# Choosing the experts from logits of rows that are not yet normalised, and normalising the rows after they are gathered

**Profiler page.** How to read it: one execution, slowest core, us unless ns; L and a number is a source line. 1 busy time by engine, 2 the same in 40 slices (tenths; PEclk the granted TensorE clock), 3 DMA queues, 4 the chain that set the end, 5 groups by cost and what they waited for, 6 DMA issues and landing times. The chain is left out here.

```text
span 544.9 us, 11270 instructions
## 1 busy us (share of the span) xinstructions
PE 508.1 (93%) x3577; PEld 479.6 (88%) x3577; DVE 319.9 (59%) x910; ACT 250.0 (46%) x597; POOL 263.1 (48%) x309
## 2 busy tenths in 40 slices
PE   6998875899999999999999999999999999999990
PEld 5876653589999999999999999999999999999990
DVE  5578978846565475556656555664665557553340
ACT  2788954234453454344444434543445345433330
POOL 6588654070364535554454544555546445453332
PEclk9999995599999999999999999999999999999996
DMA  7646333144434245223431452244243422322221
GB/s 221 232 135 185 131 128 130 40 120 140 109 80 106 38 118 135 42 51 112 126 61 34 116 126 53 42 127 116 47 118 75 109 38 46 55 40 28 30 24 20
DMA packets 41777, 50.18 MB, mean 92 GB/s; under 512 B 6167, under 2 KB 37495, under 8 KB 41743
## 3 DMA queue, kind: packets, MB, share of 16 engines
q0 software_dynamic: 14944, 18.05, 18.8%
q1 hardware_dynamic: 25439, 31.18, 17.4%
q10 hardware_dynamic: 1360, 0.53, 0.4%
HBM read 32.14 MB, written 17.59 MB: 91 GB/s over the span
## 5 line engine op out<-in xcount | busy, mean ns | idle before, releaser
L532 POOL DMA_INDIRECT out_dram<-y_out,unit_token x72 | 118.4, 1644 | 196.4 <-DMA out_dram<-y_out,unit_token 93.4
L669 ACT ACTIVATE h_f<-bank,b1T 128x384 f32<-128x384 f32 (+1 forms) x192 | 106.9, 559 | 180.8 <-PE bank L1302 178.9
L1039 DVE CAST h_hi<-h_f 128x384 fp32r<-128x384 f32 (+1 forms) x192 | 70.1, 365 | 163.0 <-ACT h_f L669 160.9
L1319 PE MATMUL bank<-w_hi,h_hi 128*128 128x256 f32 (+1 forms) x576 | 164.4, 285 | 0.1
L1321 PE MATMUL bank<-w_hi,h_lo 128*128 128x256 f32 (+1 forms) x576 | 162.3, 282 | 0.0
L1320 PE MATMUL bank<-w_lo,h_hi 128*128 128x256 f32 (+1 forms) x576 | 162.2, 282 | 0.0
L1298 PE MATMUL bank<-in_hi,w_hi 128*128 128x384 f32 (+1 forms) x384 | 125.6, 327 | 0.2
L1302 PE MATMUL bank<-in_lo,w_hi 128*128 128x384 f32 (+1 forms) x384 | 125.3, 326 | 0.0
L1299 PE MATMUL bank<-in_hi,w_lo 128*128 128x384 f32 (+1 forms) x384 | 125.3, 326 | 0.0
L1320 PEld LDWEIGHTS bank<-w_lo,h_hi 128*128 128x128 f32 (+1 forms) x576 | 104.7, 182 | 0.7
L1319 PEld LDWEIGHTS bank<-w_hi,h_hi 128*128 128x128 f32 (+1 forms) x576 | 104.5, 181 | 0.8 <-DVE h_lo L1044 0.3
(11 more groups left out here) (162 smaller groups left out, 546.5 us busy)
## 6 DMA issues: line engine op xcount, KB each, us to landing
w_raw<-in_L_ffn_W_dram SPq DMA_DIRECT2D x16, 1024.0 KB, 5.3
rows_scratch<-rows SPq DMA_DIRECT2D x8, 528.0 KB
out_dram<-x SPq DMA_DIRECT2D x16, 256.0 KB
x_sb<-in_x_dram SPq DMA_DIRECT2D x15, 256.0 KB, 3.6
out_dram<-y_out,unit_token POOLq DMA_INDIRECT x72, 3.9
b_wide<-in_L_ffn_b_dram SPq DMA_DIRECT2D x8, 128.0 KB, 3.2
gathered<-rows_scratch,unit_token POOLq DMA_INDIRECT x63, 2.9
wq_sb<-in_L_xattn_Wq_dram ACTq DMA_DIRECT2D x1, 256.0 KB, 3.6
```

The source lines that it names most:

```text
L532: pool.indirect_dma_start(out[:, :], bass.IndirectOffsetOnAxis(ap=unit_token[0:n_rows, u, j:j + 1], axis=0), y_out[0:n_rows, j, :], None, ...
L669: act.activation(h_f32[:, chunk % 3, 0:N], ps_up[chunk % 3][:, 0:N], ACT.Gelu, bias=cols(b1T, HC * e + c, 1)).then_inc(gelu_made, 1)
L1039: dve.tensor_copy(h_hi[u % 2][:, c, 0:N], h_f32[:, chunk % 3, 0:N]).then_inc(h_hi_made, 1)
L1319: pe.matmul(to, hi, w2_hi[par][:, c, :], start=(c == 0), stop=False)
```

**Starting point.**

| engine | busy in the span | 20 to 90 us (part 1) | 90 to 110 us (last routing) | 120 to 160 us (part 3) |
|---|---|---|---|---|
| PE | 508.1 us (93%) | 57.79 of 70 | 14.38 of 20 | 40.00 of 40 |
| DVE | 319.9 us (59%) | 57.59 of 70 | 16.91 of 20 | 26.13 of 40 |
| ACT | 250.0 us (46%) | 54.99 of 70 | 5.94 of 20 | 20.00 of 40 |
| POOL | 263.1 us (48%) | 48.15 of 70 | 3.05 of 20 | 13.51 of 40 |

**Task.**

```python
# x: (4, 1024, 256), ctx: (4, 64, 192), 8 experts of width 1024, 2 experts per token
x = x + xattn(layernorm(x), ctx, Wq, bq, Wk, bk, Wv, bv)      # one head, softmax over 64 keys
x = x + ffn(layernorm(x), Wg, W1, b1, W2, b2)

def ffn(x, ...):
    xf = x.reshape(T, D)                                      # T = 4096, D = 256
    gates = softmax(xf @ Wg.T)
    topw, topi = top_k(gates, 2)
    C = int(round(2 * T * 1.05 / 8))                          # capacity: 1075 slots of an expert
    # first choices of all tokens are placed before second choices; who comes after C is dropped
    buf = zeros(E, C + 1, D).at[e_ord, pos].add(xf[tok_ord])[:, :C]
    h = gelu(einsum('ecd,edh->ech', buf, W1) + b1, approximate=False)
    y = einsum('ech,ehd->ecd', h, W2) + b2
    # every token's row gets the sum of its experts' rows, each times its gate
```

**Change tried.** The experts are chosen from `gsub`, the raw logits less their maximum, since a row's positive factor changes no order; the factor is applied by POOL in `scale_logits` afterwards, for the gates alone. This takes routing two steps sooner in the pipeline, which is two steps shorter. x1 rows are stored raw, with two more columns that hold the shift and the factor of the LayerNorm; ACT applies them to each gathered tile in `normalise` (72 in all), and the instructions that wrote normalised `rows` in part 1, one of POOL and one of ACT a step, are gone. The ring of x1 grows from 4 to 8 pairs. The second tile of a pair has its variance from a Square on ACT and its mean from a matmul column, no more from DVE's batch-norm statistics. Routing constants and two ACT instructions are made ahead of the loop, `gathered` is cleared by DVE and not by POOL, the first expert's weights are split in the last 8 steps. PE places a chunk ahead of the attention matmuls of its step, and has 20 more filler matmuls (`keep_warm`) behind the loop. In part 3, scalings and bias additions stand one to two chunks sooner.

```diff
-    STEPS = PAIRS + 6
-    RR = 6
-    X1 = 4
+    STEPS = PAIRS + 4
+    X1 = 8
...
+        squares2 = tmp("squares2", [P, 2, D], BF16)
...
-            batch, rest = divmod(s - lag - 5, 2)
+            batch, rest = divmod(s - lag - 4, 2)
             return batch if rest == 0 and 1 <= batch <= TILES // 4 else None
 
         def routing_due(s, lag):
 
-            chunk, rest = divmod(s - 10 - lag, CH // 2)
+            chunk, rest = divmod(s - 8 - lag, CH // 2)
             return chunk if rest == 0 and 0 <= chunk < CHUNKS - 1 else None
-
-        def stored(p):
-
-            return rows_stored[p % RR // 2], 16 * (p // RR + 1)
...
+                sp.wait_ge(shift2_made, 2 * batch)
+                first = 2 * (batch - 1) % X1
+                sp.dma_start(rows_batches[batch - 1], x1[:, first:first + 2].rearrange("p n t d -> p (n t) d")).then_inc(rows_stored[first // 2], 16)
...
-                if batch_due(pair + 4, 1) is not None:
-                    store_rows(batch_due(pair + 4, 1))
+                if batch_due(pair + 4, 3) is not None:
+                    store_rows(batch_due(pair + 4, 3))
...
-            const(pool.memset(gathered[:], 0.0))
...
+            for part in (2, 0, 1, 3, 4, 5, 6, 7, 8):
+                routing_constants(part)
+
             def step1(s):
-                if s < 9:
-                    routing_constants(s)
...
-                    pool.wait_ge(rows1_made, p)
+                    pool.wait_ge(ssq2_made, p + 1)
                     pool.tensor_scalar(var2[:, r], mv2[:, r, :, 1], 1.0, EPS, ALU.mult, ALU.add)
-                    pool.tensor_scalar(nmean2[:, r], mv2[:, r, :, 0], -1.0, 0.0, ALU.mult, ALU.add).then_inc(var2_made, 1)
+                    pool.tensor_scalar(nmean2[:, r], x1[:, p % X1, :, ROW], float(D) ** 0.5, 0.0, ALU.mult, ALU.add).then_inc(var2_made, 1)
                     pool.wait_ge(var2_made, p + 1)
-                    pool.tensor_tensor(rstd2[:, r], var2[:, r], minus_half[:], ALU.pow).then_inc(rstd2_made, 1)
+                    pool.tensor_tensor(x1[:, p % X1, :, XW], var2[:, r], minus_half[:], ALU.pow).then_inc(rstd2_made, 1)
                     pool.wait_ge(rstd2_made, p + 1)
-                    pool.tensor_tensor(shift2[:, r], nmean2[:, r], rstd2[:, r], ALU.mult).then_inc(shift2_made, 1)
-                    pool.wait_ge(shift2_made, p + 1)
-
-
-                    pool.wait_ge(*stored(p))
-                    pool.tensor_scalar(rows[:, p % RR, 0], x1[:, p % X1, 0], rstd2[:, r, 0:1], shift2[:, r, 0:1], ALU.mult, ALU.add).then_inc(rows0_made, 1)
+                    pool.tensor_tensor(x1[:, p % X1, :, ROW], nmean2[:, r], x1[:, p % X1, :, XW], ALU.mult).then_inc(shift2_made, 1)
+                if batch_due(s, 0) is not None:
+                    scale_logits(batch_due(s, 0))
+
+            def scale_logits(batch):
+
+                first, cut = 2 * (batch - 1) % X1, slice(4 * (batch - 1), 4 * batch)
+                pool.wait_ge(gsub_made, batch)
+                pool.wait_ge(rstd2_made, 2 * batch)
+                pool.tensor_tensor(glog[:, cut].rearrange("p (n t) e -> p n t e", t=2), gsub[:, cut].rearrange("p (n t) e -> p n t e", t=2),
+                                   x1[:, first:first + 2, :, XW:RW].to_broadcast([P, 2, 2, E]), ALU.mult).then_inc(glog_made, 1)
 
             for s in range(STEPS):
                 step1(s)
+            scale_logits(TILES // 4)
...
+            act.wait_ge(routing_consts, 1)
+            for k in range(TOP_K):
+                act.activation(iota_slot[:, k], iota_odd[:], ACT.Copy, scale=(0.5 / P, -0.5 / P)[k]).then_inc(iota_scaled, 1)
...
-                if due(s, 5):
-
-                    p = s - 5
-                    act.wait_ge(shift2_made, p + 1)
-                    act.wait_ge(*stored(p))
-                    act.activation(rows[:, p % RR, 1], x1[:, p % X1, 1], ACT.Identity, scale=rstd2[:, p % 2, 1:2], bias=shift2[:, p % 2, 1:2]).then_inc(rows1_made, 1)
-                if 4 <= s < 4 + TOP_K:
-                    act.wait_ge(routing_consts, 4)
-                    act.activation(iota_slot[:, s - 4], iota_odd[:], ACT.Copy, scale=(0.5 / P, -0.5 / P)[s - 4]).then_inc(iota_scaled, 1)
-                if batch_due(s, 0) is not None:
-                    gate_exp(batch_due(s, 0))
+                if due(s, 4):
+                    p = s - 4
+                    act.wait_ge(x1_made, p + 1)
+                    if p > 1:
+                        act.wait_ge(var2_made, p - 1)
+                    act.activation(squares2[:, p % 2], x1[:, p % X1, 1, 0:D], ACT.Square, scale=float(D) ** -0.5, bias=x1[:, p % X1, 1, ROW:XW], accum_out=mv2[:, p % 2, 1, 1:2]).then_inc(ssq2_made, 1)
+                if batch_due(s, 1) is not None:
+                    gate_exp(batch_due(s, 1))
                 if routing_due(s, 1) is not None:
                     copy_counts(routing_due(s, 1))
                 for k in range(TOP_K):
                     if routing_due(s, 3 + k) is not None:
                         token_rows(routing_due(s, 3 + k), k)
-                if 8 <= s < 16:
-                    if s == 8:
+                if s >= STEPS - 8:
+                    i = s - (STEPS - 8)
+                    if i == 0:
                         act.wait_ge(w1_in, 16)
-                    if s == 12:
+                    if i == 4:
                         act.wait_ge(w2_in, 16)
-                    (w1_high, w2_high)[s // 4 - 2](0, 0, s % 4)
+                    (w1_high, w2_high)[i // 4](0, 0, i % 4)
...
+            def normalise(it, u, j):
+
+                ring, m = u % 3, tile_rows(u, j)
+                act.wait_ge(rows_in[ring], 16 * UT * (2 * it + u // 3 + (ring > 0)))
+                act.sem_inc(act_waits, 1)
+                act.activation(gathered[0:m, ring, j, 0:D], gathered[0:m, ring, j, 0:D], ACT.Identity, scale=gathered[0:m, ring, j, XW:RW], bias=gathered[0:m, ring, j, ROW:XW]).then_inc(rows_normed, 1)
...
+            for j in range(UT):
+                act.wait_ge(first_in[j], 16)
+                act.activation(gathered[:, 0, j, 0:D], gathered[:, 0, j, 0:D], ACT.Identity, scale=gathered[:, 0, j, XW:RW], bias=gathered[:, 0, j, ROW:XW]).then_inc(rows_normed, 1)
             input_high(0, 0)
             for c in range(HC):
                 if c == HC // 2:
                     input_high(0, 1)
                 gelu(0, 0, c)
+                if c < UT:
+                    normalise(0, 1, c)
...
+                    if 0 < c <= UT and (not last or u + 2 < BODY):
+                        normalise(it, u + 2, c - 1)
...
-                    if c == 4:
+                    if c == 2:
                         scale(it, u, 0)
                     if c == 5 and (not last or u + 2 < BODY):
                         input_high(it, u + 2)
-                    if c == 7:
+                    if c == 5:
...
+            dve.memset(gathered[:], 0.0).then_inc(gathered_zeroed, 1)
...
-                then(dve.scalar_tensor_tensor(out=by_row(rest, c0, c1), in0=hot[:, c0:c1, 0].rearrange("p c t e -> p c (t e)"), scalar=-2.0, in1=by_row(gexp, c0, c1), op0=ALU.mult, op1=ALU.add))
+                then(dve.scalar_tensor_tensor(out=by_row(rest, c0, c1), in0=hot[:, c0:c1, 0].rearrange("p c t e -> p c (t e)"), scalar=-3.0e38, in1=by_row(gsub, c0, c1), op0=ALU.mult, op1=ALU.add))
...
-                    if p >= X1:
-                        dve.wait_ge(rows0_made, p - X1 + 2)
-                        dve.wait_ge(rows1_made, p - X1 + 2)
+                    dve.wait_ge(rows_stored[p % X1 // 2], 16 * (p // X1 + 1))
                     for t in range(2):
-                        ins = dve.scalar_tensor_tensor(out=x1[:, p % X1, t], in0=ps_att[t][:, 0:ROW], scalar=pinv[:, r, t:t + 1],
-                                                       in1=x_sb[:, p % XR, t, 0:ROW], op0=ALU.mult, op1=ALU.add)
+                        ins = dve.scalar_tensor_tensor(out=x1[:, p % X1, t, 0:XW], in0=ps_att[t][:, 0:XW], scalar=pinv[:, r, t:t + 1],
+                                                       in1=x_sb[:, p % XR, t], op0=ALU.mult, op1=ALU.add)
...
-                    for t in range(2):
-                        ins = dve.bn_stats(stat2[:, p % 2, t], x1[:, p % X1, t, 0:D])
-                    ins.then_inc(stats2_made, 1)
+                    dve.bn_stats(stat2[:, p % 2, 0], x1[:, p % X1, 0, 0:D]).then_inc(stats2_made, 1)
...
-                batch, gated = batch_due(s, 0), batch_due(s, 1)
+                batch, gated = batch_due(s, 0), batch_due(s, 3)
                 if batch is not None:
 
-                    dve.wait_ge(rows0_made, 2 * batch + 1)
-                    dve.wait_ge(rows1_made, 2 * batch + 1)
+                    dve.wait_ge(x1_made, 2 * batch)
...
-                    for t in range(2):
-                        ins = dve.bn_aggr(mv2[:, p % 2, t], stat2[:, p % 2, t])
-                    ins.then_inc(mv2_made, 1)
+                    dve.bn_aggr(mv2[:, p % 2, 0], stat2[:, p % 2, 0]).then_inc(mv2_made, 1)
...
```

(101 more changed lines are left out.)

11 lines of the change are left out of this document (4 added, 7 removed).

**Effect.** Run time went up by 7.3%.

The changed kernel took 589.52 us (median of 4 runs, 584.21 to 593.36) against 547.54 us before: the ratio is 1.0727, with a 95% interval from 1.0652 to 1.0801. It is 42 us slower, where 540.5 us had been forecast. Sums of waits read from the profiled run are somewhat large for the median.

What follows compares the result with a forecast made beforehand. Part 1's pipeline and routing, DVE busiest, bound the kernel to about 115 us, then gapless PE matmuls. 9 us sooner in front, less 2 us at the seam and nothing in the steady state, gave 540.5 us, between 534 and 545.5.

Steps and rivals of the forecast that it cites:

- ACT's new work in part 3: Part 3's steady state: ACT takes 66 more instructions of 0.6 us, 40 us, and PE should see none of it.
- a unit ahead: Part 3's steady state: ACT's results are wanted one unit before use, so its added 40 us should not reach PE.
- the rival: Part 3: normalisations waiting for gathers stop PE 0.5 us in each of 24 units, 12 us, about 552 us; chance slower 0.06.
- The gain in the front part: First 115 us, part 1 and routing: shorter DVE work, place matmul wait and last choice, 9 us sooner in sum.
- an earlier last x1: Part 1's pipeline: 5 us of DVE's 8 us saving and 2 of its 3.8 us wait for the place matmul.
- from there to the choice: Pipeline's end: last choice, 7.8 us behind the last x1, needs only maximum and difference; 2 us counted.
- DVE's statistics: Part 1: DVE loses one of two statistics and aggregations a pair, 9 us by records, nearer 8; 5 us counted.
- The cost at the seam: Start of part 3: first gathered tiles wait for ACT, unit 0 0.7 us later, unit 1 some 1.2 us; cost 2 us.

**Why the prediction was wrong.**

**The main cause.** The prediction held that ACT's new work in part 3, the normalisation of each gathered tile (some 40 us), would not touch PE, since ACT was half idle and its results are wanted a unit ahead. The load was judged rightly and the order wrongly. With instructions of the same size on a tile that needs no gather (the gathered rows then stay unnormalised, and PE itself waits for the gather) the kernel took 540.0 us; with only the wait for the gather and no normalisation it took 562.0 us; with both, as changed, 589.5 us. ACT worked off its queue in order: while it stood at a normalisation whose gather was not in, its gelus, weight splits and scalings stood too. PE waited 36.1 us at the transposes for it. With a unit's three gathers issued in a row at the start of the step, and ACT's instructions as changed, ACT had no wait for a gather, PE waited 1.9 us, and the kernel took 542.5 us.

**What failed is "a unit ahead".** The gather is issued a unit ahead of its transposes, in chunks: the last of the three comes from POOL behind the scatter of the unit's second tile, near the end of a step of eight chunks, and the transposes stand in the middle of the next step. In the changed kernel PE came to the transposes 7.4 to 8.9 us behind the start of that gather, in the kernel before 4.9 to 6.4 us; this was enough while only PE waited for it. The change put three instructions of ACT in between, the first behind chunk 1, and each waits for all three gathers. ACT reached the first 2.7 us behind the start of the gather in the stop shown (144.48 against 141.79 us), while a gather lands in 2.9 us in the median. That spent the whole margin: even with the loads out of the way ACT had 19 waits for gathers, of 0.9 us in the mean (16.6 us), and the kernel took 550.05 us.

**Why the gather is late.** The prediction took no account of the transfers beside it. At the end of two steps in three SP issues a 1 MB load of the next expert's weights. In the changed kernel each followed the last gather of a unit by 0.5 to 0.8 us. One followed it by 0.66 us, and the gather was in only 6.53 us after its start; with the loads held back by part of a step it took 3.23 us, and the kernel 550.05 us for 589.52 us. Twelve waits of 2.85 to 4.79 us stand at the twelve loads. Gathers met loads in the kernel before too, but otherwise, as here (L348 load, L495 gather, L1283 transposes of that kernel):

```profile
196.42 0.37 SPq L348 DMA_DIRECT2D w_raw<-in_L_ffn_W_dram  x1
...
198.46 1.00 POOL L495 DMA_INDIRECT gathered<-rows_scratch,unit_token  x1 [0.30 <-issue]
...
203.49 0.76 PE L1283 MATMUL bank<-ident,gathered 128*128 128x128 f32 x5
```

There the last gather was issued 2.0 to 2.6 us behind each of the twelve loads, and by the landing events of the trace it was in 3.7 to 5.5 us after its start, for 2.9 us in the median of all gathers. The one at 198.46 us took 4.91 us, 0.12 us less than PE took to come to it. In the changed kernel the twelve beside the loads took 5.4 to 7.6 us. It was the scalings, moved up, that let POOL scatter and then gather sooner, ahead of the load: with scalings and bias additions in their old places the gathers were again 1.9 to 2.3 us behind the loads and landed in 3.7 to 5.7 us. But late gathers alone stopped nobody: with ACT's instructions on the tile that needs no gather they took 5.3 to 7.3 us, and PE never waited. The Trainium skill, page "DMA: Bandwidth & Descriptors", section "Queues, rings and completion order", has every DMA engine take turns between the queues that it has work for, a packet at a time, so that a gather and a load share the engines; the traces agree in that the gather took 3.30 us more beside the load. They don't show the turns themselves.

**The size of the rival.** The strongest way to a slower kernel was named rightly (normalisations that wait for gathers and stop PE) and priced at 0.5 us in each of 24 units, 12 us, 552 us in all, with a chance of 6% for a slower kernel. The trace shows 17 waits of PE of up to 3.9 us, 36.1 us in all. Two terms were missing from the price. One is the chain behind the wait: after the gather was in, 4.33 us of ACT's and DVE's instructions stood ahead of the third normalisation's end, among them a scaling that the same change had moved up. With the scalings and bias additions in their old places that chain was 2.91 us and the kernel took 575.6 us, although ACT then waited 71.3 us for gathers and not 48.3 us. The other is PE's clock. Part 3 grew from 415.1 us (first product at 115.6, start of the last at 530.7 us) to 465.6 us (112.8 to 578.4 us), which is 50.5 us, 14.4 us more than PE waited. Stretches of the changed kernel around the stop at 149 to 153 us, and behind the stops at 171 to 175 and 232 to 234 us, with the busy time and count of PE, PE's weight loads, DVE, ACT and POOL, then the granted clock, the share of the DMA engines and GB/s:

```profile
142.00:146.00 4.00, 4.00 (x34) 4.00 (x33) 2.06 (x6) 1.32 (x3) 2.50 (x3) 1.00 0.84 211
...
150.00:154.00 4.00, 1.22 (x7) 1.23 (x7) 2.63 (x8) 2.67 (x6) 1.33 (x1) 0.79 0.00 0
154.00:156.00 2.00, 2.00 (x12) 2.00 (x11) 0.50 (x2) 0.00 (x0) 1.34 (x2) 0.57 0.57 62
156.00:158.00 2.00, 2.00 (x18) 2.00 (x17) 0.38 (x2) 0.93 (x3) 0.00 (x0) 1.00 0.27 71
...
176.00:178.00 2.00, 2.00 (x17) 2.00 (x16) 0.00 (x0) 0.21 (x1) 1.28 (x2) 1.00 0.56 65
...
234.00:236.00 2.00, 2.00 (x13) 2.00 (x12) 0.82 (x2) 0.00 (x0) 1.70 (x2) 0.55 0.14 6
```

Behind the stop the clock was granted at 0.57 for two microseconds, mostly the lower level of 1.2 GHz, and matmuls that run 0.12 us apart came 0.21 us apart. The kernel before had 1.00 in every 4 us from 120 to 520 us; the changed one was below that in 16 of the 95 stretches of 4 us from 120 to 500 us. One less the granted clock, times 4 us and summed over the 16, gives 15 us; this is an estimate, and an upper one, as part of those stretches was idle, but it is of the size of the 14.4 us. The length of a stop didn't decide alone: of the twelve stops of PE of 1.78 to 3.91 us nine were followed by the lower clock, also two of 2.0 us, and one of 3.36 us (at 171 us) wasn't. With the wait alone, and stops of up to 2.4 us, two stretches of 100 were low. The page "TensorE: Matmul & The Clock Gate" of the Trainium skill, section "HAM oscillation — how this bites in real kernels", tells the same story of a kernel whose waits for transfers made the clock fall again and again; this trace agrees in that the clock fell behind nine stops and came back each time.

**The gain in the front part.** The prediction summed 9 us: 7 us for an earlier last x1 and 2 us from there to the choice. The token table came 4.27 us sooner, and part 3's first product 2.75 us. The last x1 came 2.43 us sooner, and not 7 us: the routing of the chunk before, which used to stand behind it on DVE, now stands ahead for the most part, and so most of the 8 to 9 us of DVE's statistics that the change removes didn't come through. How much each held back was not separated. From x1 to the choice it took 3.56 us and not 7.82 us, a gain of 4.26 us, twice the estimate. From the choice to the table it then took 14.33 us for 11.91 us: the last chunk's choice was done at 91.31 us, but PE still had table products and eight of the new fillers in its queue, with the granted clock at 0.50, and counted at 93.78 us. The fillers alone took 1.88 us there. By this reading they stood on the path; no run without them shows it.

**The cost at the seam.** It was put at 2 us, 0.7 for unit 0 and 1.2 for unit 1. From the table's last instruction to part 3's first product it took 9.47 us for 7.95 us before, so 1.5 us. Unit 1's transposes began 4.8 us behind that product for 4.5 us before, so 0.3 us. The sum was about right, its shares were not.

**What the change is worth without the stops.** With each unit's three gathers issued in a row at the start of the step, and the rest as changed, the kernel took 542.5 us, 4.5 us less than the 547.0 us of the kernel before beside it. The direction of the sum was right for what it counted; a wait in one queue, which it put at nothing, cost 47 us (589.5 against 542.5 us), ten times that gain.

One thing stays open: with the wait taken away part 3 took 412.3 us (112.34 to 524.67 us), 2.8 us less than in the kernel before, although PE shows no wait in either. It is spread over the units, most of which took 0.04 to 0.2 us less. No run isolates that.

**What to carry to other kernels.**

Before you give an in-order engine an instruction that reads a transfer, compare the landing time, the longest and not the median, with the moment at which the engine comes to it, and list what stands behind it in the queue; idle share says nothing on this. A wait costs its own length and then the whole chain that the stopped engines must work off before the bottleneck gets its operand, so instructions that wait for a third engine don't belong between. And a transfer that nobody waited for may have had almost no margin left (0.12 us in the closest case of the kernel before): when a new reader moves closer to it, or its issue moves, look which large loads are issued beside it, and move the issue, of the gather or of the load, first.

**What the runs showed of the hardware that was not expected.**

A gather of 128 rows of about 1 KB was in after 3.23 us by itself and 6.53 us after its start with a 1 MB load issued 0.66 us behind it: being first in time did not protect it. Twelve gathers issued 0.5 to 0.8 us ahead of such a load took 5.4 to 7.6 us, while twelve issued 2.0 to 2.6 us behind one, in the kernel before, took 3.7 to 5.5 us. After a stop of PE of 3.61 us the granted clock of a stretch of 2 us was 0.57, and after one of 2.03 us it was 0.55, so that a stop cost more than its length; after one of 3.36 us it stayed at 1.00. With the wait alone, and stops of at most 2.4 us, 98 of 100 stretches of 4 us kept 1.00.
